# The sync engine waits for landed loads between its issues in the opening of a recurrent-block kernel

**Profile.** How to read it: one execution, slowest core, us unless ns; L and a number is a source line. 1 busy time by engine, 2 the same in 40 slices (tenths; PEclk the granted TensorE clock), 3 DMA queues, 4 the chain that set the end, 5 groups by cost and what they waited for, 6 DMA issues and landing times.

```text
span 105.8 us, 1914 instructions; the slowest of 8 cores (103.7 to 105.8 us)
## 1 busy us (share of the span) xinstructions
PE 99.8 (94%) x702; PEld 86.1 (81%) x702; DVE 71.8 (68%) x153; ACT 53.0 (50%) x114; POOL 6.2 (6%) x15
## 2 busy tenths in 40 slices
PE   6979979999999999999999999999999999999970
PEld 4738869988977898898889898889887889888970
DVE  0497569948987964995596975397677796603441
ACT  5183758249448617843765664556456734230000
POOL 2073450000000000000000000000000000000000
PEclk9999999999999999999999999999999999999999
DMA  2989999999999999999999999999100000000211
GB/s 62 256 136 267 289 297 339 311 321 297 297 303 307 282 321 351 314 283 317 339 331 336 292 330 319 332 304 353 77 0 0 6 0 0 3 0 0 99 50 50
DMA packets 6344, 22.67 MB, mean 214 GB/s; under 512 B 832, under 2 KB 1344, under 8 KB 6336
## 3 DMA queue, kind: packets, MB, share of 16 engines
q1 hardware_dynamic: 6336, 22.57, 68.4%
HBM read 22.04 MB, written 0.52 MB: 213 GB/s over the span
## 4 chain that ended last, share of the span: by engine, by line
PE 82%; DMA 9%; SPq 3%; DVE 1%; issue 1%; ACT 1%; DVEq 0%
PE gate L513 24%; PE turned L603 24%; PE up L513 23%; DMA raw<-in_wB 9%; PE turned L611 7%; PE gate L611 2%; SPq L210 1%; PE turned L615 1%; SPq L208 1%; DVE wlo L377 1%; ACT whi L288 1%; DVE late L489 0%; SPq L219 0%; SPq L213 0%; DVE xn L503 0%
## 5 line engine op out<-in xcount | busy, mean ns | idle before, releaser
L377 DVE TENSOR_TENSOR wlo<-raw,whi 128x512 fp32r<-128x512 f32 x30 | 19.7, 686 | 4.6 <-ACT whi L288 4.2
L327 ACT ACTIVATE hhi<-h 128x256 fp32r<-128x256 f32 x24 | 10.0, 418 | 24.5 <-DVE h L455 24.5
L288 ACT ACTIVATE whi<-raw 128x512 fp32r<-128x512 f32 x30 | 17.5, 618 | 4.0 <-DMA raw<-in_wB 4.0
L603 PE MATMUL turned<-wdown,hhi 128*128 128x512 f32 x28 | 11.7, 416 | 0.0
L455 DVE SCALAR_TENSOR_TENSOR h<-up,vecs,sg 128x256 f32<-128x256 f32 x14 | 6.7, 481 | 7.1 <-PE up L513 7.0
L603 PE MATMUL turned<-wdown,hlo 128*128 128x512 f32 x28 | 11.0, 393 | 0.0
L468 DVE TENSOR_TENSOR hlo<-h,hhi 128x256 fp32r<-128x256 f32 x24 | 10.0, 419 | 1.0 <-ACT hhi L327 1.0
L385 DVE TENSOR_SCALAR wint<-raw 128x1024 f16<-128x1024 int32 x14 | 9.5, 682 | 0.0
L281 ACT ACTIVATE wdown<-raw 128x512 fp32r<-128x512 int32 x14 | 8.6, 617 | 0.0
L513 PE MATMUL gate<-xhi,wint 128*128 128x256 f16 x56 | 8.6, 275 | 0.0
L513 PE MATMUL up<-xhi,wint 128*128 128x256 f16 x56 | 8.4, 273 | 0.0
(11 more groups left out here) (109 smaller groups left out, 193.9 us busy)
## 6 DMA issues: line engine op xcount, KB each, us to landing
raw<-in_wA SPq DMA_DIRECT2D x14, 768.0 KB, 11.5
raw<-in_wB SPq DMA_DIRECT2D x7, 768.0 KB, 12.5
fraw<-in_wfuse SPq DMA_DIRECT2D x7, 256.0 KB, 13.0
raw<-in_wB SPq DMA_DIRECT2D x3, 512.0 KB, 10.0
raw<-in_wB SPq DMA_DIRECT2D x3, 256.0 KB, 12.1
xrow<-in_x SPq DMA_DIRECT2D x2, 256.0 KB, 3.5
lraw<-in_wlocal SPq DMA_DIRECT2D x2, 128.0 KB, 3.4
lraw<-in_wlocal SPq DMA_DIRECT2D x1, 256.0 KB, 6.6
```

The source lines that it names most:

```text
L288: act.activation(whi[:, b % WB, PARTS[p]], raw[:, u % RAW, PARTS[p]], ACT.Copy).then_inc(s_whi[p], 1)
L327: act.activation(hhi[:, u % HB, :], h32[:, u % 2, :], ACT.Copy).then_inc(s_hhi, 1)
L377: dve.tensor_tensor(wlo[:, b % WB, part], raw[:, u % RAW, part], whi[:, b % WB, part].bitcast(F32), ALU.subtract).then_inc(s_wlo[p], 1)
L603: ins = pe.matmul(acc[i][:, :], h[:, u % HB, i * P:(i + 1) * P], w, start=(n == 0 and p == 0), stop=(last and p == len(passes) - 1))
```

**Timings so far.**

| what | value |
| --- | --- |
| median of 3 runs | 106.83 us (106.5 to 106.9) |
| the profiled execution | 107.6 us, span of its slowest core 105.8 us |
| spans of the eight cores | 103.7 to 105.8 us |
| TensorE matmul busy | 99.8 us, 94% of the span |
| VectorE, ScalarE busy | 71.8 us, 53.0 us |
| DMA | 22.67 MB, mean 214 GB/s |
| chain that ended last | PE 82%, DMA 9%, sync engine's queue 3% |

**Reference program.**

```python
def reference(x, ...):                       # x: 2 x 1024 x 512
    xn = layernorm(x)
    s = attn(xn)                             # below
    g = silu(ffn(xn))                        # integer weights times scales, FF = 1792
    return x + s * g

def attn(h):                                 # S = 128, F = 1248, G = 6
    approx_up = h @ up_w.T
    delta = h @ gate_w.T - local_point
    out = approx_up @ local_approx_output.T
    for m in 1..G:
        dterm = sign(delta)**m * exp(log(abs(delta)) * m - discount_factor[m - 1])
        tmp = dterm * approx_up              # for m > 4 only where abs(delta) <= 2.5
        out = out + tmp @ fuse_weight[:, :, m - 1].T
    return out + silu(h @ ffn_gate_w.T) * (h @ ffn_up_w.T) @ ffn_down_w.T

def ffn(h):
    return (silu(h @ gate_w.T) * (h @ up_w.T)) @ down_w.T
```

**Patch.** Between the loads of the opening the sync engine now waits until an earlier load has landed. `s_x[1]` is the second of the two row tiles, `s_local[n]` the n-th load of `wlocal`, `s_part[u][0]` gate and up of unit u. The order of the loads, their sizes and their number stay.

```diff
--- before.py
+++ after.py
@@ -215,16 +215,25 @@
             def last(u):
                 sp.dma_start(target(u)[:, DOWN], source(u)[:, DOWN]).then_inc(s_part[u][1], 16)
 
+
+
+            sp.wait_ge(s_x[1], 16)
             gate_and_up(0)
+            sp.wait_ge(s_local[1], 16)
             sp.dma_start(vecs[:, :], vec).then_inc(s_vec, 16)
             gate_and_up(1)
+            sp.wait_ge(s_local[2], 16)
             gate_and_up(2)
+            sp.wait_ge(s_part[0][0], 16)
             last(0)
 
             sp.dma_start(target(SPLIT), source(SPLIT)).then_inc(s_raw[SPLIT % RAW], 16)
+            sp.wait_ge(s_part[1][0], 16)
             last(1)
             last(2)
             for u in range(SPLIT + 1, UNITS):
+                if u == SPLIT + 1:
+                    sp.wait_ge(s_part[2][0], 16)
                 before = u - RAW
                 if before >= 0:
                     if ORDER[before] == "A":
```

**After the run.** Run time went up by 1.1%.

The changed kernel took 108.11 us (median of 10 runs) against 106.43 us (10 runs) for the kernel before. The ratio is 1.0107, with a 95% interval of 1.0072 to 1.0142: slower by about 1.1%.

What follows compares the result with a forecast made beforehand. The prediction took TensorE waiting for weights before unit 1 as the bound: of 1.08 us idle there, ScalarE's and VectorE's queues may keep 0.2 to 0.3, so about 0.8 us less, 106.0 us, range 105.1 to 107.2.

Steps and rivals of the forecast that it cites:

- What bounds the kernel: In the opening, TensorE waits for weights; unit 1 starts at 15.65 us and the end moves with it one for one.
- when the second chunk would be issued and land: Gate and up of unit 1: landing near 12 us rather than 14.05, at 260 to 350 GB/s.
- The 1.08 us: TensorE's idle time before 15.65 us, bounding the gain: 0.73 unit 1 low part, 0.23 unit 0 high, 0.12 between local products.
- The stated way to the other side: Low rate after 5 us is latency, not sharing; first chunk lands 1.7 us later, time 108.5 us; slower had chance 0.22.

Runs made afterwards that it cites:

- three early waits alone: Changed kernel without its three later waits, keeping those ahead of gate and up of units 0, 1 and 2; ratio to the kernel before 1.0113.
- three later waits: Changed kernel without the waits ahead of units 0 to 2, keeping those ahead of the down parts and units 3 and 4; ratio to the kernel before 0.9963.

**Why the prediction was wrong.**

**The main cause.** The change made the kernel slower because the sync engine waits for the second load of the local weights before it issues gate and up of unit 1. With that wait alone added to the kernel before, the ratio of the times was 1.0118 (1.0047 to 1.0189); with that wait alone taken out of the changed kernel it was 1.0015 (0.9977 to 1.0054), against 1.0107 with it. On the slowest core of the changed kernel's trace that load landed at 7.49 us; unit 1 was issued at 7.88, where the kernel before issued it at 4.0, it landed at 13.54, and TensorE waited 0.81 us for it. On another core, which issued it at 6.74, TensorE waited 1.25 us. Added over the eight cores of one execution, TensorE's waits for unit 1 were 3.47 to 3.72 us in the three kernels with this wait and at most 1.71 us in the four without it. The slowest core sets the time.

**What bounds the kernel: right.** The prediction said that the start of unit 1 on TensorE moves the end one for one. In the changed kernel core 5 starts it at 13.56 us and has a span of 103.5, core 7 at 15.16 us and has 105.3: 1.60 us apart at the start, 1.8 at the end. On all eight cores the span less that start is 89.9 to 90.3 us. Of the 1.60 us, 0.81 are core 7's wait for unit 1, and 0.63 had come about ahead of it: on core 7 TensorE came out of the local products, and began unit 0, that much later.

**The step that failed: when the second chunk would be issued and land.** The prediction had the first chunk land near 9.5 us in place of 11.14 and the second near 12 in place of 14.05, so that about 0.8 us would be saved. On the slowest core of the changed kernel the copies that wait for them began at 10.56 and 13.56 instead, and the kernel became about 1.1% slower. For the second chunk it worked out no issue time, and the one time that it named for a small local load was 3.4 us, a median on one core. The local load that now gates unit 1 took 5.39 us on the slowest core of the changed kernel. With its wait alone it took 6.14 us, on a core where unit 1 was issued at 8.62. A shorter transfer (5.66 us where it had been 10.04) does not pay for an issue that comes 3.90 us later (7.88 less 3.98) when the early transfer takes 7.9 to 9.5 us on five other cores of the kernel before (from the issue to the copy that waited for it). The start of ScalarE's copy of unit 1 stayed where it was on average over the cores, 12.67 us before and 12.74 after (sums of eight, 101.33 and 101.89, divided by eight), where the prediction had 2 us less for the second chunk. The latest copy of these two executions did fall, from 14.05 to 13.56, but the first of the two was slower than the timed runs of its kernel.

**The gain was read from one core, and from one execution.** The 1.08 us were the idle time of the slowest core of an execution of 107.6 us, while 10 timed runs of that kernel took 106.15 to 107.12. In 25 further runs of that kernel, taken beside the experiments and counted in their ratios, the span of the slowest core was 104.7 to 106.2 us, with a median of 105.2; 105.8 was reached in four of them. In the six of the changed kernel that its ratio counts it was 105.3 to 106.5, with a median of 106.0. On the other seven cores of the profiled execution TensorE waited at most 0.5 us for unit 1, and their spans were 103.7 to 105.3 us. A bound on a gain has to be taken from the next slowest core too: it had a span of 105.3 us and waited 0.21 us for unit 1. With that wait gone it ends at 105.1, which is 0.7 us below 105.8.

**The stated way to the other side: near the time, by another road.** It said that the first chunk would need its 8.1 us again, land 1.7 us later and give 108.5 us. The time came close to this, but the first chunk was not the cause. Issued between 4.29 and 5.22 us, its copy began at 10.07 us on average over the cores, against 10.20 us when it was issued at 3.05. With the first chunk held back alone, the ratio was 1.0013 (0.9968 to 1.0059). So 1.1 to 2.2 us of head start for the first chunk bought nothing that shows.

**What the Trainium skill says of it.** The page "DMA: Bandwidth & Descriptors", section "Rules for kernel authors", tells an author who wants a DMA to overlap compute to issue it early and to wait on its semaphore late. These runs agree in part: the one wait in front of unit 1, whose landing is on TensorE's path, cost 1.2% by itself, but issuing unit 0 later cost nothing that shows (1.0013). The same page, in the section "Anatomy of one DMA — SWDGE (gpsimd) path", says that DMA engines do not wait on semaphores, and that the wait is made by the issuing sequencer before dispatch. The section is on DMAs issued from GpSimd; here the sync engine issues them, and the trace agrees: everything that stands behind the wait in program order, the vector load at 7.51 us and units 1 and 2 from 7.88, went out only after 7.49.

**What remains open.** Why the second local load lands at about 5.2 us on one core and at 7.5 or 8.2 on another was not tried. The rate falls to 85 to 145 GB/s in several slices between 4 and 10 us of the changed kernel's slowest core, and to 48 GB/s in one slice of the kernel before, and no run here isolates the reason. Nor is it known why the transfer behind a late issue is quick on some cores: with the three early waits alone, one core issued unit 1 at 7.75 us, began its copy at 11.63 and had a span of 104.2 us, another issued it at 8.12, began the copy at 13.88 and had 106.4. The same wait also holds back the vector load and unit 2; no run parts them from unit 1, which is on the chain that ended last. Whether the three later waits gain anything is also open: 0.9963 (0.9927 to 1.0000).

**What to carry to other kernels.**

A wait in the queue that issues the loads delays everything behind it, so price it with the latest landing over all cores, not with a median on one core, and place it only ahead of loads whose landing has slack. Limiting what is in flight cut the time from issue to landing, 10.0 to 5.7 us for 512 KB, and still lost, because the late issue took it back on the core that counts. When cores differ by 2 us in a trace, lay all of them side by side, and look at the spread over several executions, before reading a gain from the slowest.

**What the runs showed of the hardware beyond that.**

With only the wait on the row tile added to the kernel before, one core of the profiled execution had a span of 106.4 us without any wait for unit 1. The view by stretches of that core (us from the start; busy time of TensorE's matmuls and weight loads, VectorE, ScalarE and GpSimd; granted TensorE clock, DMA share, GB/s) shows a lower clock on the way:

```profile
6.00:8.00 2.00, 1.34 (x9) 0.73 (x8) 1.89 (x5) 1.82 (x4) 0.32 (x2) 1.00 0.91 261
8.00:10.00 2.00, 1.49 (x8) 1.10 (x8) 1.34 (x3) 0.72 (x2) 1.93 (x4) 1.00 0.95 307
10.00:12.00 2.00, 2.00 (x12) 1.84 (x12) 1.56 (x3) 1.55 (x4) 1.27 (x4) 0.68 1.00 301
12.00:14.00 2.00, 2.00 (x12) 2.00 (x11) 1.23 (x3) 1.61 (x4) 1.01 (x1) 0.50 1.02 314
14.00:16.00 2.00, 2.00 (x18) 2.00 (x18) 1.46 (x5) 0.21 (x1) 0.00 (x0) 0.97 0.98 269
```

TensorE was busy for only 1.34 and 1.49 of 2.00 us (it waited 0.97 us there for the high part of the local weights), then its granted clock was 0.68 from 10 to 12 us and 0.50 of full speed (1.2 of 2.4 GHz) from 12 to 14 although it was busy throughout, and 12 matmuls ran where 18 ran in the stretch after. That the idle time brought the lower clock is not shown: on another core of the same execution TensorE was busy for 0.87 us from 8 to 10 us, and the granted clock stayed at 1.00. The clock is not the cause of the loss: in the six executions of the changed kernel that its ratio counts, the slowest core's mean clock was 1.000 in five and 0.997 in one.

The other surprise is the spread between cores that run the same program: in one execution of the kernel with only the wait on the second local load added, that wait, on the same 128 KB load, ended at 7.00 us on one core and at 8.25 us on another, and the two spans were 103.7 and 107.0 us.
